# Order of VectorE's work in an attention step: each probability row scaled in its own step, ahead of the query and key scalings

### Which function is being tuned?

```python
def _L0_xattn_ref(hidden_states, cross_attention_states, attention_mask, Wq, Wk, Wv, Wo, q_norm_w, k_norm_w):
    H, KVH, HD = (32, 8, 128)
    q = (hidden_states @ Wq.T).reshape(bsz, q_len, H, HD).transpose(0, 2, 1, 3)
    k = (cross_attention_states @ Wk.T).reshape(bsz, kv_len, KVH, HD).transpose(0, 2, 1, 3)
    v = (cross_attention_states @ Wv.T).reshape(bsz, kv_len, KVH, HD).transpose(0, 2, 1, 3)
    q = _rmsnorm(q, q_norm_w)
    k, v = jnp.repeat(k, GROUPS, axis=1), jnp.repeat(v, GROUPS, axis=1)
    k = _rmsnorm(k, k_norm_w)
    scores = jnp.einsum('bhqd,bhkd->bhqk', q, k) * scale + attention_mask
    probs = jax.nn.softmax(scores.astype(jnp.float32), axis=-1).astype(q.dtype)
    out = jnp.einsum('bhqk,bhkd->bhqd', probs, v)
    return out.transpose(0, 2, 1, 3).reshape(bsz, q_len, H * HD) @ Wo.T
x = x + jnp.tanh(g_xattn[0]) * _L0_xattn_ref(_layernorm(x, axis=-1), ctx_4096, ...)
```

### What was edited?

In the first attention layer `normalise` works on tile n in step n, where it worked on tile n-1. It stands behind `probs_lo` of tile n-2, and `early` stands behind it, where `early` stood directly behind `row_shift`. The second attention layer keeps its order. No instruction is added or removed.

```diff
@@ -1390,12 +1390,14 @@
                     n = i * TILES + s
                     if current:
                         row_shift(layer, n, s)
-                        if layer == 0 and (more or s < HALF):
-                            early(i, s)
-                    if (current and s >= 1) or (prev and s < 1):
+                    if layer == 1 and ((current and s >= 1) or (prev and s < 1)):
                         normalise(layer, n - 1, s - 1)
                     if (current and s >= 2) or (prev and s < 2):
                         probs_lo(layer, n - 2, s)
+                    if layer == 0 and current:
+                        normalise(layer, n, s)
+                        if more or s < HALF:
+                            early(i, s)
                     if s % 4 == 2 and ((current and s > 2) or (prev and s == 2)):
                         output_lo(layer, i, s)
                     if s in OUT_ROWS and (prev if OUT_ROWS[s] < 0 else current):
```

### Where does the old version spend its time?

One profiled execution on the slowest core, in us unless ns is written; L12 is line 12 of the kernel. 1 busy time (PEld: TensorE's weight loads), 2 busy tenths in 40 slices (PEclk: granted clock), 3 DMA queues, 4 the chain that ended last, 5 costly groups with the idle time before them and its releaser, 6 DMA issues.

```text
span 1334.5 us, 19024 instructions
## 1 busy us (share of the span) xinstructions
PE 1158.9 (87%) x6196; PEld 953.1 (71%) x6196; DVE 895.1 (67%) x1816; ACT 625.8 (47%) x1717; POOL 235.0 (18%) x194
## 2 busy tenths in 40 slices
PE   3779898998989898998777868899999999777998
PEld 2668777777768777786566747778788888556786
DVE  4367777778777777776557883466566666666663
ACT  3356666766666566764322122354454544532100
POOL 3132232313132232301000030010120110103000
PEclk9789999999999999998978988899999999978999
DMA  5021121202121121101221010002010010121000
GB/s 181 1 71 56 48 64 55 71 28 75 39 71 55 47 63 55 47 33 64 66 79 42 0 36 1 13 30 70 25 36 6 24 29 1 54 69 64 1 0 32
DMA packets 27816, 60.09 MB, mean 45 GB/s; under 512 B 3922, under 2 KB 6995, under 8 KB 27764
## 3 DMA queue, kind: packets, MB, share of 16 engines
q1 hardware_dynamic: 27060, 58.88, 14.0%
q10 hardware_dynamic: 704, 0.53, 0.1%
HBM read 51.01 MB, written 8.39 MB: 45 GB/s over the span
## 4 chain that ended last, share of the span: by engine, by line
PE 44%; issue 30%; DVE 9%; POOL 8%; ACT 6%; DMA 2%; POOLq 0%; ACTq 0%; DVEq 0%; SPq 0%
PE psum L216 13%; PE psum L217 12%; PE psum L218 12%; POOL pairs L321 6%; DVE pairs L221 4%; PE psum L705 3%; POOL small L345 2%; ACT pairs L1041 2%; PE psum L892 1%; ACT plain L1029 1%; POOL pairs L668 1%; DMA plain<-w_w 1%; ACT plain L422 1%; DMA plain<-x_in 1%; ACT plain L1065 1%
## 5 line engine op out<-in xcount | busy, mean ns | idle before, releaser
L216 PE MATMUL psum<-pairs 128*128 128x512 f32 (+7 forms) x1584 | 601.8, 380 | 15.4 <-DVE pairs L221 6.7
L217 PE MATMUL psum<-pairs 128*128 128x512 f32 (+7 forms) x1584 | 573.8, 362 | 0.0
L218 PE MATMUL psum<-pairs 128*128 128x512 f32 (+7 forms) x1584 | 571.9, 361 | 0.0
L221 DVE TENSOR_TENSOR pairs<-psum,pairs 128x512 fp32r<-128x512 f32 (+4 forms) x480 | 280.3, 613 | 272.5 <-ACT pairs L1041 190.5
L216 PEld LDWEIGHTS psum<-pairs 128*128 128x128 f32 (+2 forms) x1584 | 301.0, 190 | 68.5 <-issue 14.6
L218 PEld LDWEIGHTS psum<-pairs 128*128 128x128 f32 (+2 forms) x1584 | 299.4, 189 | 48.5
L217 PEld LDWEIGHTS psum<-pairs 128*128 128x128 f32 (+2 forms) x1584 | 300.9, 190 | 38.2
L321 POOL TENSOR_TENSOR pairs<-plain,pairs 128x512 fp32r<-128x512 f32 (+2 forms) x120 | 161.5, 1351 | 514.8 <-ACT pairs L315 514.8
L705 PE MATMUL psum<-ident,plain 128*128 128x128 f32 x896 | 141.1, 287 | 64.3 <-DVE plain L1300 42.1
L1029 ACT ACTIVATE plain<-plain,small 128x512 f32<-128x512 f32 x128 | 92.4, 722 | 191.4 <-DVE small L1288 191.4
L705 PEld LDWEIGHTS psum<-ident,plain 128*128 128x128 f32 x896 | 106.7, 145 | 101.2 <-DVE plain L1300 65.1
(11 more groups left out here) (100 smaller groups left out, 808.1 us busy)
## 6 DMA issues: line engine op xcount, KB each, us to landing
plain<-w SPq DMA_DIRECT2D x80, 256.0 KB, 2.6
w_scratch<-plain SPq DMA_DIRECT2D x14, 512.0 KB, 3.0
plain<-w_scratch SPq DMA_DIRECT2D x14, 512.0 KB, 3.5
plain<-w_w SPq DMA_DIRECT2D x14, 512.0 KB, 4.5
plain<-w_qkv SPq DMA_DIRECT2D x24, 192.0 KB, 2.3
plain<-ffn_w SPq DMA_DIRECT2D x14, 256.0 KB, 2.8
plain<-w_o SPq DMA_DIRECT2D x16, 192.0 KB, 2.7
plain<-ctxT SPq DMA_DIRECT2D x4, 512.0 KB, 6.8
```

The source lines that it names most:

```text
L216: pe.matmul(o, a[0], b[0], start=first, stop=False)
L217: pe.matmul(o, a[0], b[1], start=False, stop=False)
L218: return pe.matmul(o, a[1], b[0], start=False, stop=last)
L221: return dve.tensor_tensor(pr[1], src, pr[0].bitcast(F32), ALU.subtract)
```

### How long did it take before?

| what | value |
|---|---|
| median of 3 runs | 1337.63 us (1328.84 to 1340.24) |
| profiled execution, time | 1336.25 us |
| profiled execution, span | 1334.5 us |
| TensorE matmul busy | 1158.9 us (87%) |
| VectorE busy | 895.1 us (67%) |
| ScalarE busy | 625.8 us (47%) |
| GpSimd busy | 235.0 us (18%) |
| mean granted clock of TensorE | 0.944 of full |
| 310 to 380 us: TensorE, VectorE, ScalarE busy | 64.13, 54.13, 47.80 of 70 us |

### What did the forecast say?

The prediction took VectorE and TensorE to set the pace by turns in the first attention; about 5 plus 3 less 1 us, summed as +6 us per half head, gave +90 us in 15 half heads: 1425 us, range 1380 to 1462.

### What happened to the run time?

Run time went up by 9.3%.

The changed kernel takes 1459.32 us (median of 4 runs, 1458.15 to 1463.9) against 1337.32 us before: 122 us more, a ratio of 1.093 (95% interval 1.0875 to 1.0985). The profiled execution took 1458.77 us, its span is 1457.0 us.

The account below looks back on a forecast made before the run.

Parts of the forecast that it names:

- VectorE's filler: First attention, VectorE's wait of about 1.4 us for ScalarE: query and row scaling leave it, VectorE idles, scales behind the subtraction.
- TensorE stalls at both query transposes: First attention: first transposes start near 327.8 instead of 324.74; at the second TensorE waits about 2.7 us more.
- these two steps cost about 5 us: The two steps with query scalings, first attention: together they cost VectorE about 5 us per half head.
- nearly every step grows by 0.6 us: VectorE's eight steps per half head: nearly each grows 0.6 us, some absorbed where ScalarE is late: about +3 us.
- the seventh (step 6) gives 1 us back: Seventh step of a half head: the earlier copy gives back about 1 us.
- The addition itself: First attention: the terms sum to about +6 us per half head, in 15 half heads +90 us.
- The strongest rival: First attention: VectorE's idle time harmless, TensorE's 40.4 us waits vanish, near 1295 us; chance of over 1% faster 0.05.
- VectorE is never seen waiting for TensorE: First attention before the change: VectorE never waits for TensorE; it waits 102.0 us for ScalarE's copy.

### Why was the prediction right, and where its size was short?

In each step VectorE adds the mask and takes the maximum (the min operation), ScalarE takes the exponential and then copies a transposed row of an earlier tile, and VectorE subtracts to form that row's low part. A half head has eight such steps, 0 to 7; the query scalings stand in steps 1 and 2, the key scaling in step 5. The change put the scaling of the new row, the query scalings and the key scaling behind the subtraction.

The main cause: VectorE does its list in order, so the query scalings now stood behind its wait for ScalarE's copy, and TensorE, which needs the scaled queries for its next transposes, stood 116.5 us waiting for them in 30 waits where it had stood 12.8 us. With the query and key scalings alone put back in their place, the kernel took 1361.2 us and not 1459.3: 98 of the 122 us are gone. With only these scalings moved it took 1401.5 us, 63 us more than the kernel before.

- That VectorE's filler, the work it did while waiting for ScalarE, is moved out of its wait: right. VectorE's idle time between the min operation and the subtraction is 1.36 to 1.37 us in most steps of the changed kernel, as was read from the trace before (1.4 us). Its wait for the copy rose from 103.5 to 234.1 us. With the row scaling alone behind the subtraction the kernel took 1361.2 us (ratio 1.018 to the kernel before); with it inside the wait, in the same step for the same row, 1340.9 us (1.003).
- That TensorE stalls at both query transposes: right. In one half head it stalled 5.35 and 2.61 us; foretold were 1.17 plus about 3, and 2.7. The first is longer because TensorE ran out of other work 1.4 us ahead of the min operation. Counted from the start of the min operation the transposes came 3.99 us later and not 1.35, so 2.6 us of delay for the 3 foretold. With the query scaling of step 1 alone put back the kernel took 1414.5 us; with the one of step 2 and the key scaling put back too, 1361.2 us. So the first carries about 45 us and the rest about 53.
- That these two steps cost about 5 us: mis-sized, and this is the term that fell short. Its own delays of 3 and 2.7 us already make more than 5. The two steps measure 15.45 us instead of 8.42, +7.0 us. The sum left out TensorE's clock: after the stall of 5.35 us the matmuls ran for 4.33 us at a granted clock of 0.50, about 2.2 us lost by an estimate from these rows, where the clock had been 1.00. It was so in 14 half heads. No run changes the clock and nothing else; its price is read from the traces.
- That nearly every step grows by 0.6 us, together about 3 us, and the seventh (step 6) gives 1 us back: the net is about right, the parts are not. The six steps without the two stalls measure +1.5 us in sum; only three of them grow clearly (0.45, 0.61 and 0.96 us), and the seventh gave back 0.25 us. With the row scaling alone moved a half head grew by 1.8 us and not by eight times 0.6.
- The addition itself was loose: 5 plus 3 less 1 is 7 and not 6 us per half head, 105 us and not 90. With 7.0 and 1.5 us it is 8.5 us, and 15 half heads give 127 us; measured were 122. The range, 1380 to 1462 us, held the time by less than 3 us, and was not worked out from rows.
- The strongest rival, that the 40.4 us for which TensorE waits for the scaled row vanish and the time falls to 1295 us: most of those waits did go (10.2 us left), but no time came of it. Even in the order that lost nearly nothing by the earlier row, inside VectorE's wait and with the queries in place (1340.9 us), TensorE waited about as long as before, at the query transposes (25.5 us) and for the subtraction (38.3 us). Why is argued and not shown: where TensorE waits, the chain of VectorE and ScalarE still sets the pace, so the wait turns up at the next thing that TensorE needs from it.
- That VectorE is never seen waiting for TensorE holds before the change, but for two waits of about 2 us. In the changed kernel VectorE stood idle 32.9 us in 16 waits ahead of the min operation, which by the times in the trace are waits for TensorE's scores. This is how TensorE's stall comes back to VectorE and lengthens its steps.

The clock drop after an idle stretch bears on a rule of the Trainium skill, page "TensorE: Matmul & The Clock Gate", section "HAM oscillation — how this bites in real kernels": waits between bursts of matmuls can send the array back to half rate, so that the next burst starts cold and pays on top of the wait. By that rule a long stall costs more than its own length, and the trace agrees: 0.50 over the 4.33 us of busy TensorE behind the 5.35 us stall, 1.00 in both steps before the change. The length of the stall alone does not decide it: with the row scaling alone moved, the clock stayed at 1.00 behind a stall of 2.62 us and fell behind one of 2.67 us at the same place.

### What carries over to other kernels?

When an engine that works in order waits on a partner in each step, look at what fills that wait before moving it: work put behind the wait can lengthen the step by its whole length, and whatever another engine needs next comes late by the wait as well. What another engine needs soonest should stay in the wait. A large wait of a busy engine need not be a gain in store; ask where the wait will go when its first cause is taken away. And price a new stall of TensorE with some of the matmuls behind it at half the clock: here 4.33 us of them ran at 0.50 to 0.57 behind the stalls of 4.2 to 5.6 us, and behind some of the stalls of 2.6 to 3 us, though not all, the clock fell too.

### What did the runs show of the hardware?

VectorE's scaling of a 128x512 row, 0.49 us as a rule, took 1.33 us when a GpSimd subtraction (1.28 us) had started just before it. Timelines of the kernel after, VectorE first, then GpSimd:

```profile
358.21 1.33 DVE L1300 TENSOR_SCALAR plain<-plain,small 128x512 f32<-128x512 f32 x1
```

```profile
357.98 1.28 POOL L321 TENSOR_TENSOR pairs<-plain,pairs 128x512 fp32r<-128x512 f32 x1 [0.43 <-ACT pairs L315]
```

VectorE's ends at 359.54, 0.28 us behind GpSimd's end at 359.26. In VectorE's timeline of this layer 17 row scalings of the kernel after take more than 0.6 us, and 25 of the kernel before. Each ends 0.27 to 0.29 us behind the end of a GpSimd subtraction that had started 0.2 to 1.2 us before it. The Trainium skill, page "SBUF — State Buffer", section "Who interferes with whom", says that VectorE in a mode that uses two ports, which a tensor_scalar can enter, shares a port pair with GpSimd, and that whoever issues first holds it for the whole instruction while the other is blocked. The trace agrees in kind, with these durations; it does not show the mode. No run here takes the GpSimd work away, so how much of a step's time hangs on it was not measured.
